# One image piece formed with zeros outside, and channel sums beside tiled products, in a GroupNorm and convolution kernel

### What does this kernel compute?

```python
def _gn(v, G=32, eps=1e-5):
    g = v.reshape(B_, G, C_ // G, H_, W_)
    m = jnp.mean(g, axis=(2, 3, 4), keepdims=True)
    s = jnp.var(g, axis=(2, 3, 4), keepdims=True)
    return ((g - m) / jnp.sqrt(s + eps)).reshape(v.shape)

def _L0_conv_ref(x, merge_w, merge_b):      # x is 16 x 192 x 128 x 128, float32
    edges = depthwise_conv3x3(x, [[0,-1,0],[-1,4,-1],[0,-1,0]])   # zeros outside
    y = conv1x1(x + edges, merge_w)         # 192 -> 192 channels
    return y + merge_b[None, :, None, None]

x = x + _L0_conv_ref(_gn(x), L0_conv_merge_w, L0_conv_merge_b)
```

### Which lines change?

Stream b's product, one 128x128 matmul with block-diagonal weights, becomes two 64x64 tiles. Between it and the next products, one step of the next image's channel sums is issued in four tiles of 64 partitions by 32 columns, in the quadrants that the two do not use; there are 16 steps for an image where there were 8. The first piece's `q` is formed with zeros outside, ahead of the means; its `z` and the carried row are corrected with the mean afterwards, and the padding of the other rows is filled after that. The core of the diff:

```diff
-SUMS_AT = (0, 2, 4, 5, 7, 8, 10, 11)
+
+SUM_STEPS = 2 * SUBS
+
+
+def sum_steps(p):
+
+    img, j = divmod(p, 2 * SUBS)
+    steps = (0, 1) if j == 14 else (2,) if j == 15 else (j + 3,) if j < 13 else ()
+    return [(img + (2 if j > 13 else 1), k) for k in steps if img + (2 if j > 13 else 1) < B]
...
-        mean = sb("mean", [P, 2])
-        pairs = sb("pairs", [P, 9, 2])
-        neg_excess, neg_var, std, rstd0, rstd_sq, newton, newton_factor, rstd, mean_rstd = (
-            pairs[:, n, :] for n in range(9))
+        mean = sb("mean", [P, STREAMS])
+        pairs = sb("pairs", [P, 8, 2])
+        neg_excess, neg_var, std, rstd0, newton, newton_factor, rstd, mean_rstd = (pairs[:, n, :] for n in range(8))
...
+            for k in range(STEPS):
+                statistics(0, k)
+            deviation(0)
             act.wait_ge(bits_set, 1)
             seed(0)
             seed(1)
...
+                if j == 13 and img + 1 < B:
+                    deviation(img + 1)
...
-            def add_to_pads(img, r, count):
-                p0 = at(img, r)
-                rows = ring_rows[:, p0:p0 + count, :].rearrange("p r (t c) -> p r t c", c=BLOCK)
-                pads_a, pads_b = rows[:, :, 0:2, 0:BLOCK:W + 1], rows[:, :, 2, 0:BLOCK:W + 1]
-                dve.tensor_scalar(pads_a, pads_a, mean[:, 0:1], None, ALU.add)
-                return dve.tensor_scalar(pads_b, pads_b, mean[:, 1:2], None, ALU.add)
-
-            def add_to_edge(img, n, part):
-
-                row = edges[:, img % 2, n * ROW:(n + 1) * ROW]
-                dve.wait_ge(edges_loaded[img % 2], 16 * (img // 2 + 1))
-                dve.tensor_scalar(row[:, n * BLOCK:(n + 1) * BLOCK], row[:, n * BLOCK:(n + 1) * BLOCK],
-                                  mean[:, 0:1], None, ALU.add)
-                dve.tensor_scalar(row[part, 2 * BLOCK:], row[part, 2 * BLOCK:], mean[part, 1:2], None, ALU.add)
-
-            def means_and_first_pads(img):
+            def variance(img):
                 dve.wait_ge(group_stats_ready, img + 1)
-                dve.tensor_copy(mean[:, :], group_stats[:, :, 0]).then_inc(mean_ready, 1)
+                dve.tensor_copy(mean[:, 0:1], group_stats[:, 0, 0:1])
+                dve.tensor_copy(mean[:, 1:3], group_stats[:, :, 0]).then_inc(mean_ready, 1)
                 dve.wait_ge(mean_ready, img + 1)
                 for n in range(2):
-                    op = dve.scalar_tensor_tensor(out=neg_excess[:, n:n + 1], in0=mean[:, n:n + 1],
-                                                  scalar=mean[:, n:n + 1], in1=group_stats[:, n, 1:2],
-                                                  op0=ALU.mult, op1=ALU.subtract)
+                    m = mean[:, n + 1:n + 2]
+                    op = dve.scalar_tensor_tensor(out=neg_excess[:, n:n + 1], in0=m, scalar=m,
+                                                  in1=group_stats[:, n, 1:2], op0=ALU.mult, op1=ALU.subtract)
                 op.then_inc(neg_excess_ready, 1)
-                add_to_edge(img, 0, slice(0, CB))
                 dve.wait_ge(neg_excess_ready, img + 1)
                 dve.tensor_scalar(neg_var, neg_excess, 0.0, GN_EPS, ALU.min, ALU.subtract).then_inc(neg_var_ready, 1)
-                add_to_pads(img, 0, HALF // 2).then_inc(pads_ready, 1)
...
+                dve.wait_ge(step, 4 * img + 1)
+                for n in range(2):
+                    r = rstd0[:, n:n + 1]
+                    op = dve.scalar_tensor_tensor(out=newton[:, n:n + 1], in0=r, scalar=r, in1=neg_var[:, n:n + 1],
+                                                  op0=ALU.mult, op1=ALU.mult)
+                op.then_inc(step, 1)
...
+            def mean_of(*shape):
+
+                m = mean[:, :]
+                if len(shape) == 2:
+                    m = m.unsqueeze(1)
+                return m.unsqueeze(len(shape) + 1).broadcast_to([P, *shape[:-1], STREAMS, shape[-1]])
+
+            def correct_first(img):
+
+                g = SUBS * img
+                rows = z[:, g % 2, :].rearrange("p (r t c) -> p r t c", t=STREAMS, c=BLOCK)
+                dve.wait_ge(first_z_ready, img + 1)
+                top = rows[:, 0, 0, 1:1 + W]
+                dve.tensor_scalar(top, top, mean[:, 0:1], None, ALU.subtract)
+                top = rows[0:CB, 0, 2, 1:1 + W]
+                dve.tensor_scalar(top, top, mean[0:CB, 2:3], None, ALU.subtract).then_inc(top_corrected, 1)
+                dve.wait_ge(top_corrected, img + 1)
+                sides = rows[:, :, :, 1:1 + W:W - 1]
+                dve.tensor_tensor(sides, sides, mean_of(SUB, 2), ALU.subtract).then_inc(z_ready, 1)
+
+            def correct_first_carry(img):
+                dve.wait_ge(carried, (SUBS - 1) * img + 1)
+                left = q[:, 0:ROW].rearrange("p (t c) -> p t c", c=BLOCK)[:, :, 1]
+                dve.tensor_tensor(left, left, mean[:, :], ALU.add).then_inc(first_carry_corrected, 1)
+
+            def fill_pads(img):
+
+                first = SUB
+                while first < HALF:
+                    p0 = at(img, first)
+                    count = min(HALF - first, RING - p0)
+                    pads = ring_rows[:, p0:p0 + count, :].rearrange("p r (t c) -> p r t c",
+                                                                    c=BLOCK)[:, :, :, 0:BLOCK:W + 1]
+                    dve.tensor_tensor(pads, pads, mean_of(count, 2), ALU.add)
+                    first += count
+                dve.wait_ge(edges_loaded[img % 2], 16 * (img // 2 + 1))
+                row = edges[:, img % 2, ROW:].rearrange("p (t c) -> p t c", c=BLOCK)
+                dve.tensor_scalar(row[:, 1], row[:, 1], mean[:, 1:2], None, ALU.add)
+                dve.tensor_scalar(row[CB:P, 2], row[CB:P, 2], mean[CB:P, 2:3], None, ALU.add).then_inc(pads_ready, 1)
...
-                    dve.wait_ge(pads_ready, 2 * img + 1)
+                    dve.wait_ge(edges_loaded[img % 2], 16 * (img // 2 + 1))
                     dve.tensor_tensor(q[:, 1:ROW], edges[:, img % 2, 1:ROW], flat(img, 0, 1)[:, 0:ROW - 1], ALU.add)
...
-                if s == SUBS // 2 - 1:
-                    dve.wait_ge(pads_ready, 2 * img + 2)
+                    dve.wait_ge(pads_ready, img + 1)
...
+                if g % SUBS == 1:
+                    dve.wait_ge(first_carry_corrected, g // SUBS + 1)
...
+                                         op0=ALU.mult, op1=ALU.subtract).then_inc(z_ready if s else first_z_ready, 1)
...
+            neighbours(0)
             reduce_sums(0)
             dve.wait_ge(consts_loaded, 16)
-            means_and_first_pads(0)
-            neighbours(0)
-            scales(0)
-            other_pads(0)
...
+                if s == 0:
+                    variance(img)
                 neighbour_sum(g)
                 if s == 0:
+                    scales(img)
+                    stencil(g)
+                    correct_first(img)
+                    carry(g)
+                    fill_pads(img)
+                    correct_first_carry(img)
+                    total_bias(img)
+                    neighbours(g + 1)
+                elif s == 1:
                     stencil(g)
                     carry(g)
-                    total_bias(img)
                     neighbours(g + 1)
                 elif s < SUBS - 1:
                     carry(g)
                     neighbours(g + 1)
                     stencil(g)
-                elif img + 1 < B:
-                    reduce_sums(img + 1)
-                    stencil(g)
-                    means_and_first_pads(img + 1)
-                    neighbours(g + 1)
-                    scales(img + 1)
-                    other_pads(img + 1)
                 else:
                     stencil(g)
+                    if img + 1 < B:
+                        reduce_sums(img + 1)
+                        neighbours(g + 1)
...
-            def sum_channels(img, c):
+            def sum_channels(img, k):
+
+                c, h = divmod(k, 2)
                 landed(pe, SUBS * img + c)
-                if c == 0 and img > 0:
+                if k == 0 and img > 0:
                     pe.wait_ge(sums_ready, img)
-                for t in range(2):
-                    for h in range(2):
-                        n = 2 * t + h
-                        op = pe.matmul(xsum[SEL * n:SEL * (n + 1), :], const[:, CONST_SEL],
-                                       data(img, SUB * c + PAIR * h, PAIR)[:, t],
-                                       start=c == 0, stop=c == SUBS - 1)
-                if c == SUBS - 1:
+                xt = data(img, SUB * c + PAIR * h, PAIR)
+                for part, n in ((slice(0, CB), CB), (slice(CB, P), 0)):
+                    for t in range(2):
+                        op = pe.matmul(xsum[n + SEL * t:n + SEL * (t + 1), :], const[part, CONST_SEL], xt[part, t],
+                                       start=k == 0, stop=k == SUM_STEPS - 1)
+                if k == SUM_STEPS - 1:
                     op.then_inc(xsum_ready, 1)
...
```

(41 more changed lines are left out.)

### What does the profiler show before the change?

The page is one execution under the profiler, slowest core; times in us unless marked ns, Lnnn a source line. Parts: engine busy times, 40 slices in busy tenths (PEclk is TensorE's granted clock), DMA queues, the critical chain, the costliest instruction groups (busy, mean ns, idle before and its releaser), DMA issues.

```text
span 1615.8 us, 13745 instructions
## 1 busy us (share of the span) xinstructions
PE 1514.1 (94%) x4972; PEld 449.3 (28%) x4972; DVE 1426.6 (88%) x909; ACT 1326.2 (82%) x1538; POOL 3.2 (0%) x5
## 2 busy tenths in 40 slices
PE   4499999999999999999999999999999999999898
PEld 1223232232322323232232222323222232222222
DVE  2799999899989989899898899989999899889995
ACT  5599887898878889788897888889887897879654
POOL 0000000000000000000000000000000000000000
PEclk8699999999999999999999999999999999999999
DMA  9277676776767767676776767767677666766323
GB/s 403 113 278 282 267 282 243 287 277 247 279 238 287 278 260 279 239 281 269 276 280 234 285 253 287 277 248 270 250 283 277 253 274 254 285 243 267 154 124 158
DMA packets 39379, 416.86 MB, mean 258 GB/s; under 512 B 4368, under 2 KB 4368, under 8 KB 6544
## 3 DMA queue, kind: packets, MB, share of 16 engines
q1 hardware_dynamic: 39312, 415.99, 65.9%
HBM read 211.50 MB, written 204.47 MB: 257 GB/s over the span
## 4 chain that ended last, share of the span: by engine, by line
PE 79%; DVE 17%; issue 2%; DMA 1%; ACT 1%; DVEq 0%; SPq 0%
PE ps L453 15%; PE ps L455 15%; PE ps L458 14%; PE ps L459 13%; PE ps L454 12%; DVE q L341 8%; PE xsum L406 7%; DVE z L349 4%; DVE z L361 4%; DMA const<-consts_dram 1%; DVE q L354 0%; PE ps L467 0%; PE small L417 0%; PE small L433 0%; PE small L435 0%
## 5 line engine op out<-in xcount | busy, mean ns | idle before, releaser
L349 DVE TENSOR_TENSOR z<-q 128x3118 f32<-128x3118 f32 x128 | 435.8, 3405 | 85.2 <-PE ps L460 84.5
L341 DVE TENSOR_TENSOR q<-ring 128x3119 f32<-128x3119 f32 (+1 forms) x128 | 427.5, 3340 | 11.8 <-DVE q L354 3.1
L361 DVE SCALAR_TENSOR_TENSOR z<-ring,z 128x3118 f32<-128x3118 f32 x128 | 435.2, 3400 | 0.6
L210 ACT COPY ps<-ring 128x1536 f32<-128x1536 f32 x256 | 374.1, 1461 | 33.5 <-PE ps L467 11.2
L219 ACT ACTIVATE ring<-ps,bias 128x1024 f32<-128x1024 f32 x256 | 283.4, 1107 | 92.8 <-PE ps L456 92.1
L453 PE MATMUL ps<-z,wts 128*128 128x512 f32 x512 | 302.5, 673 | 58.1 <-DVE z L361 58.1
L456 PE MATMUL ps<-z,wts 64*128 64x512 f32 x512 | 297.7, 661 | 0.0
L455 PE MATMUL ps<-z,wts 64*128 64x512 f32 x512 | 297.7, 661 | 0.0
L222 ACT ACTIVATE ring<-ps,bias 128x512 f32<-128x512 f32 x256 | 175.9, 687 | 145.8 <-PE ps L460 145.8
L458 PE MATMUL ps<-z,wts 128*128 128x512 f32 x512 | 291.1, 649 | 0.0
L459 PE MATMUL ps<-z,wts 128*64 128x512 f32 x512 | 276.7, 620 | 0.0
(11 more groups left out here) (61 smaller groups left out, 513.3 us busy)
## 6 DMA issues: line engine op xcount, KB each, us to landing
ring<-x_dram SPq DMA_DIRECT2D x128, 1560.0 KB, 6.5
out_dram<-ring SPq DMA_DIRECT2D x128, 1560.0 KB, 5.1
edges<-x_dram SPq DMA_DIRECT2D x16, 390.0 KB, 7.2
const<-consts_dram SPq DMA_DIRECT2D x1, 625.0 KB, 10.9
```

The costliest lines, as they stand in the source:

```text
L210: act.copy(ps[:, p % 2, :, :].rearrange("p t (r c) -> p t r c", c=W), rows).then_inc(seeded, 1)
L341: dve.tensor_tensor(q[:, ROW + 1:ROW + n], flat(img, r, whole)[:, 1:n], flat(img, r + 1, whole)[:, 0:n - 1], ALU.add).then_inc(q_ready, 1)
L349: dve.tensor_tensor(z[:, g % 2, 1:n - 1], q[:, 1:n - 1], q[:, ROW + 2:ROW + n], ALU.add).then_inc(s_ready, 1)
L361: dve.scalar_tensor_tensor(out=zs, in0=flat(img, SUB * s, SUB)[:, 1:n - 1], scalar=5.0, in1=zs, op0=ALU.mult, op1=ALU.subtract).then_inc(z ...
```

### How long did it take before?

| | |
|---|---|
| time, median of 3 runs | 1620.74 us (1620.38 to 1621.4) |
| the profiled execution | 1617.6 us, span 1615.8 us |
| TensorE (PE) busy | 1514.1 us, 94% |
| VectorE (DVE) busy | 1426.6 us, 88% |
| ScalarE (ACT) busy | 1326.2 us, 82% |
| DMA, mean over the span | 258 GB/s |

### What happened to the run time?

Slower: a run takes 1.9% more time than it did.

The changed kernel takes 1651.21 us (median of 4 runs, 1650.34 to 1651.34) against 1620.56 us before (4 runs, 1617.34 to 1621.4). The ratio is 1.0192, with a 95% interval of 1.0174 to 1.0209: it is 1.9% slower, 31 us. The profiled execution has a span of 1649.4 us, where 1615.8 us stood before.

What follows compares the result with a forecast made beforehand. TensorE and VectorE, both about 89.2 us an image, set the pace; with sums off TensorE's row, VectorE would limit. 1620.7 - 84 (`z` waits) - 7 (start) = 1530 us, between 1508 and 1572.

Steps and rivals of the forecast that it cites:

- The step that failed: Mid-image on TensorE: b's tiles and a sum step run side by side in free quadrants, the slot staying near 1.1 us.
- the way to the other side: Sum tiles do not run beside b's two; 240 half steps each take about 1 us; slower, chance 0.09.
- about 1740 us: End time forecast if each of 240 half steps takes a slot of about 1 us, where 120 took one before.
- 89.2 us of TensorE's work an image: TensorE before the change: eight pieces, 8 x (2 x 5.07 + 1.01) us; expected to fall to about 81 us.
- a shorter start: Kernel start: first `q` (3.4 us) fits VectorE's 10.29 us idle, PSUM seeds leave the first statistics' way; about 7 us gained.
- VectorE as the new limit: Per image: VectorE at about 89 us limits, with TensorE about 81 us and ScalarE 83 us.
- the 84 us that VectorE waited for a `z` buffer: VectorE's 84.5 us total wait for L460 to return a `z` buffer; removing it was to gain about 84 us.
- VectorE's own work hardly changes: VectorE over the kernel, 1426.6 us before: two padding passes go, corrections of the same size come.
- a few remaining waits at the image boundary: Between images: some waits may remain, as the first `z` hangs on means, scales and a correction; no size given.

### Why was the prediction wrong?

It said 1530 us and faster; the kernel took 1651 us, where it took 1621 us before. The main cause: the sum tiles do not run beside stream b's tiles, because they have another width. In the changed kernel the 64x64 tiles of b start at 807.72 us, the 64x32 tiles of the sums at 808.74 and the next product at 809.73, 2.01 us for the two, and a half piece (4 rows) takes 6.02 us instead of 5.07. With b cut into 64x32 tiles and nothing else changed, both start within 0.02 us, share 1.02 us, and the kernel takes 1553.3 us: 98 us, all that separates a slower kernel from a faster one, hang on the width of two tiles. The other way round it holds too: with b left in 64x64 tiles and half of the sums taken in two 64x64 tiles it took 1551.7 us, with half of the sums in two 64x32 tiles 1648.8 us. The Trainium skill states in TensorEngine Tiling (Array Packing), Key Properties: "Changing tiling mode (not just tile) drains the TensorE". Under Available Configurations there, the Trainium skill has 64x64 and 64x32 as two entries, and these traces agree, with about 1.0 us for each of two steps against 1.02 us for both together.

The step that failed is the one that kept b and the sums together near 1.1 us; they took 2.01 us. The prediction concluded from two steps that ran side by side in the kernel before that free quadrants would do so as well. One is a sum step, eight instructions in 1.07 us, the other the two halves of the product behind b (L459 and L460), which start together:

```profile
808.28 0.59 PE L459 MATMUL ps<-z,wts 128*64 128x512 f32 x1
808.28 0.59 PE L460 MATMUL ps<-z,wts 128*64 128x512 f32 x1
```

Both examples are tiles of one size: all 128x32 in the one, both 128x64 in the other. Nothing in this timeline showed two sizes at once, and every change of size in it stands at the border of two slots. The prediction did name the way to the other side, sum tiles that take slots of their own, but without the cause and at a chance of 9%.

The time that it gave for that case, about 1740 us, was too high. It was 120 added slots of 1 us on the time before, but the whole change shows 31 us, and the tiles put alone into the kernel before show 73 us (1693.4 us, a single run). The prediction counted 89.2 us of TensorE's work an image and no loss, while an image took 97.5 us: 91.7 us of work with the small products of the statistics, and 5.8 us lost. Before, TensorE waited about 3.2 us an image for the second piece's `z`, and then ran at the lower clock, 1.2 GHz, for some microseconds (a pair of instructions took 2.08 us, not 1.13). With the tiles alone 3.7 us an image are lost, with the whole change 1.4 us. A loss that shrank when TensorE got more to do was thus left as it was. The Trainium skill describes a clock that falls when TensorE idles, in TensorE: Matmul & The Clock Gate, Part 1; here the granted clock goes from 1.00 to 0.59 between two stretches of 4 us, at the end of a wait of 3.2 us, and stays at 1.00 around one of 1.2 us.

The prediction put a shorter start at about 7 us: right. The mean products, with which TensorE begins an image, start 7.8 us earlier with the whole change (48.9 us, not 56.7), and 7.7 us earlier where only the first piece and the order at the image boundary were changed and the products of b and the sums were left as before.

It took VectorE as the new limit and the 84 us that VectorE waited for a `z` buffer as the gain: right in kind where the tiles do run together, smaller in size. With b in 64x32 tiles VectorE has the largest share of the last chain (57%), but the time is 1553 us, 23 us above the forecast 1530: VectorE still waits 25.2 us for a `z` buffer. The prediction had that wait go to nothing. In the changed kernel itself it is 83.0 us.

That VectorE's own work hardly changes was right, 1426.6 us before and 1429.7 us after.

It expected a few remaining waits at the image boundary, for the first `z`: the wrong place. The wait that matters stands inside the image, where VectorE first forms the next piece's `q` ahead of a stencil and so leaves 14.7 us between two `z`. The change only moves it from the second piece to the third. With the new first piece and the new order alone it is still 3.0 us; that kernel took 1598.9 us, 21 us less than before, 8 of them at the start. The two parts do not add up: 73 less 21 would be 52 us, and together they cost 31. A likely reason, read from the loss per image, is that a TensorE with more to do waits less; no run separates what each part gives the other.

### What carries over to other kernels?

Before putting two products side by side in free quadrants, write down the tile size of each. In these runs they shared time only where all tiles had one size, so cut the larger to the smaller size even if that doubles the instructions; tiles that differ in rows alone were not tried. Evidence that tiles run together counts only for the sizes that it shows. And when work is added to the busiest engine, look first for what it now waits for: part of the cost can be paid out of those waits, and here, it seems, also out of the clock that they cost.

### What was not expected of the hardware?

The prediction took free quadrants to be enough, whatever the tile size; 64x64 and 64x32 tiles in different quadrants took 2.01 us one after the other, and 1.02 us where all were of one size. Sixteen instructions in eight 64x32 tiles took 1.02 us, no longer than four in two 64x64 tiles (1.02 us). A sum step with two of its four tiles (four instructions, a quarter of the array) took 0.99 us, as long as the full one (eight instructions, half of the array): in these traces a slot cost the same at a quarter, a half and the whole of the array.
